# A two-layer feature-interaction kernel (CIN): bursts of a whole chunk, with layer 1's rests shared by VectorE and GpSimd

## The chip, the cores and the metric

The kernel runs on one core of one Trainium2 chip. The metric is the device time of one execution, in microseconds (us). The kernel before takes 1641.11 us, the median of 3 runs (1640.89 to 1641.81).

## What is computed

x has 1024 samples of 64 fields with 32 entries each. Both layers sum over all pairs of a field of x and a field of a second operand (layer 1: x itself; layer 2: half of layer 1's output). Cut to what matters:

```python
def _cin_layer(x0, hidden, W, b, n_fields, h_prev):
    Wr = W.reshape(W.shape[0], n_fields, h_prev)
    z = jnp.einsum('ofh,bef,beh->boe', Wr, x0, hidden) + b[:, None]
    return jax.nn.relu(z)
z1 = _cin_layer(x0, x0, W1, b1, F, F)             # 128 outputs from 64 x 64 pairs
direct1, nxt = (z1[:, :H1, :], z1[:, H1:, :])     # 64 go out, 64 go on
z2 = _cin_layer(x0, hidden1, W2, b2, F, H1)       # 64 outputs from 64 x 64 pairs
y = jnp.sum(jnp.concatenate([direct1, z2], axis=1), axis=-1)
```

## The kernel before, in words

The 32768 columns (samples x entries) are worked through in 32 chunks of 1024. A **tile** is 128 partitions x 1024 columns of products: a row of x with one rotation of its fields ("fine") times a row with a coarser rotation ("coarse"). A **group** is four tiles with the same coarse rows. A chunk has 4 groups of layer 1 (16 tiles; index q, 128 groups in all) and 8 groups of layer 2 (32 tiles; index g, 256 groups in all). Layer 1 needs each unordered pair once only, so it has half as many tiles.

The path of one **layer 1 group** (from q = 6 on): the coarse row is fetched by DMA into `x_coarse` (SBUF); ScalarE copies it into `coarse_ps` (PSUM, two buffers; `copy1`, L871); VectorE multiplies it with four fine rows of `x_fine` in one instruction of 128x4096 (`group1`, L556) and writes `pairs1` (2 groups deep). ScalarE rounds each tile to the reduced matmul type, into `high1` (`round_high`, L896; HIGHS = 6 tiles deep). GpSimd makes the **rest** of each tile, `low1 = pairs1 - high1` (`rest`, L497), in the place of the tile itself. TensorE does for each tile and each half of its columns high x w_hi, high x w_lo (L718), and, after the four highs of the group, rest x w_hi (L727). Both inputs of a rest, `pairs1` and `high1`, lie in SBUF; of a product of VectorE one input (`x_fine`) lies in SBUF and one (`coarse_ps`) in PSUM.

The path of one **layer 2 group**: layer 1's second half (`h_base`) is rotated by DMA on SBUF into `h_coarse` (`rotate_hidden`, issued by SP; HC = 3 deep), copied by ScalarE into `coarse_ps` (`copy2`, L884), multiplied by VectorE (`group2`, L578) into `pairs2` (3 groups deep) and taken by TensorE in full fp32 (L748, 16 matmul records a group). Of every second group GpSimd makes the fourth tile (`help2`, L513), from `x_fine` and `h_coarse`, both in SBUF; VectorE's instruction then has 3072 columns in place of 4096. `is_helped` says which; the last 11 groups are helped as well.

Beside these there are, for each chunk, the squares of the fields (ScalarE L839, L841; GpSimd's rest of them, L490; one matmul for each half chunk, L680), the ReLUs with their sums (ScalarE L907, L923, L936; VectorE `reduce1` L585 and `reduce2` L594), and, every 8 chunks, a transpose and a store (`turn`, `copy_out`, `store`).

The order of the work is written out by hand on each engine, in steps k of half a chunk: 2 groups of layer 1, then the 4 groups of layer 2 that `burst2` gives (LAG = 10 groups behind). VectorE has the same order (`vector_order`), shifted by one group of layer 2. The first 6 groups of layer 1 are done whole in fp32 (`whole1`, L703), out of chunk 0's `x_fine`, whose first rows SP fetches first; TensorE begins with WARM = 3 matmuls on zeros (L764) and two shifts of the first row (`shift_rows`, L660).

Of the kernel before, what the change touches and what calls it, by code (L numbers as in the profile page):

```python
# [6 lines left out]
O1 = 2 * H1  # L7
# [10 lines left out]
NA = 4  # L18
# [3 lines left out]

NQ = NCH * L1G
NG = NCH * L2G
LAG = 10
LAST_K = (NG - 1 + LAG) // 4
# [4 lines left out]
HIGHS = 6  # L31
PAIRS2 = 3
XC = 2
HC = 3
# [10 lines left out]
WARM = 3  # L45
# [4 lines left out]
def burst2(k):  # L50

    return [g for g in range(4 * k - LAG, 4 * k - LAG + 4) if 0 <= g < NG]


def part2(k, j):

    return [g for g in burst2(k) if (g + LAG) % 4 == j]


def vector_order():  # L60


    for q in (*range(WHOLE - 1), WHOLE, WHOLE - 1):
        yield 1, q
    yield 2, 0
    yield 2, 1
    yield 1, WHOLE + 1
    for j in range(3):
        for g in part2(FIRST_K - 1, j):
            yield 2, g  # L70
    for k in range(FIRST_K, LAST_K + 2):
        if 2 * k < NQ:
            yield 1, 2 * k
            yield 1, 2 * k + 1
        for g in part2(k - 1, 3):
            yield 2, g
        for j in range(3):
            for g in part2(k, j):
                yield 2, g
# [22 lines left out]
def is_helped(g):  # L102
    return g % 2 == 1 or g > 2 * NQ - LAG - 2


def helped(g):
    return sum(is_helped(k) for k in range(g + 1))
# [15 lines left out]
def cin_program(nc, xT, w1t, w2t, small, y):  # L123
# [7 lines left out]
    with ctx:  # L131
# [52 lines left out]
        first_rows = sem("first_rows")  # L184
# [20 lines left out]
        lo_made = sem("lo_made")  # L205
        shift_zero = sem("shift_zero")
# [95 lines left out]

        @block.sync
        def _(sp):
            def load_fine(c, a, n):
# [8 lines left out]
                if c >= FINE and a + n == NA:  # L314

                    sp.wait_ge(helped_made, helped((c - FINE) * L2G + L2G - 1))
# [20 lines left out]
            def rotate_hidden(last):  # L337
# [15 lines left out]
                if last >= 0:  # L353
                    sp.wait_ge(copied, copies(seq2(last)))
                    if is_helped(last):
                        sp.wait_ge(helped_made, helped(last))
# [20 lines left out]
            def load_first(a):  # L377
                for u in range(2):
                    sp.dma_start(x_fine[F * u:F * u + F, 0, a],
                                 x_rows(xT, 2 * a + u, 0)).then_inc(first_rows if a + u == 0 else first_fine[a], 16)  # L380
# [4 lines left out]
            for a in range(NA):  # L385
                load_first(a)
                load_w1(0, a)
# [20 lines left out]
            rotate_hidden(2)  # L408
            rotate_hidden(3)
            rotate_hidden(4)  # L410
            load_coarse(10)
            load_coarse(11)
            for k in range(FIRST_K, LAST_K + 2):
                for g in part2(k - 1, 3):
                    rotate_hidden(g)
                for g in part2(k, 0):
                    rotate_hidden(g)
                if k % 2 == 0:
                    load_fine(k // 2 + 1, 0, 2)
                    load_fine(k // 2 + 1, 2, 1)  # L420
                if 2 * k == NQ:
                    rotate_last()
                load_coarse(2 * k + 4)
                for g in part2(k, 2):
                    rotate_hidden(g)
                load_coarse(2 * k + 5)
                for g in part2(k, 1):
                    rotate_hidden(g)
                if k % 2 == 0:
                    load_fine(k // 2 + 1, 3, 1)  # L430
                if k % (2 * GRP) == 5 and k > 5:
                    store(k // (2 * GRP) - 1)
# [9 lines left out]
        def _(pool):  # L442
# [41 lines left out]
            def square_rests(k):  # L484

                n = k - 2 * FIRST_SQ
                if n < 0 or 2 * k >= NQ:
                    return
                pool.wait_ge(squares_made, 2 * FIRST_SQ + n + 1)
# [4 lines left out]
            def rest(q, a):  # L494
                t = (q - WHOLE) * NA + a
# [4 lines left out]
            def help2(g):  # L500
                if not is_helped(g):
                    return
# [10 lines left out]
                nc.gpsimd.tensor_tensor(products2(g)[:, NA - 1], x_fine[:, (g // L2G) % FINE, NA - 1],  # L513
                                        coarse, ALU.mult).then_inc(helped_made, 1)

            for k in range(FIRST_K - 1, LAST_K + 2):
                square_rests(k)
                for a in range(NA + 1):
                    if a == 2 and k < FIRST_K:
                        help2(1)  # L520
                    if a == NA and k < FIRST_K:
                        help1(7)
                    if a == 2 and k >= FIRST_K:
                        for g in part2(k - 1, 3):
                            help2(g)
                    if a < NA and 2 * k < NQ:
                        rest(2 * k, a)
                if 2 * k < NQ:
                    for a in range(NA):
                        rest(2 * k + 1, a)  # L530
                for j in range(3):
                    for g in part2(k, j):
                        help2(g)

        @block.vector
        def _(dve):
# [9 lines left out]
            def group1(q):  # L546
# [6 lines left out]
                elif q > 6:  # L553
                    dve.wait_ge(tiles1_used, (q - PAIRS1 + 1) * NA)
                n = NA - (q in HELPED1)
                nc.vector.tensor_tensor(products1(q)[:, 0:n], x_fine[:, c % FINE, 0:n], spread(s, n),  # L556
                                        ALU.mult).then_inc(pairs_made, 1)
# [7 lines left out]
            def group2(g):  # L565
# [11 lines left out]
                n = NA - is_helped(g)  # L577
# [23 lines left out]
            dve.wait_ge(first_rows, 16)  # L601
            for a in range(NA):
                dve.wait_ge(first_fine[a], 32 if a else 16)
                if a == 0:
                    dve.wait_ge(shifted, 1)
                tile1(0, a)
                sum_weights(a)
                if a == 0:
                    dve.wait_ge(shifted, 2)
# [14 lines left out]
            for a in range(NA - 1):  # L624
                tile1(5, a)

            dve.wait_ge(diag_hi_made, 1)
            nc.vector.tensor_tensor(diag_r[SQ:2 * SQ, :], diag[SQ:2 * SQ, :], y_sb[SQ:2 * SQ, 0:O1],
                                    ALU.subtract).then_inc(diag_lo_made, 1)
# [4 lines left out]
            for j in range(3):  # L634
                for g in part2(FIRST_K - 1, j):
                    group2(g)
            for k in range(FIRST_K, LAST_K + 2):
                if 2 * k < NQ:
                    group1(2 * k)
                    group1(2 * k + 1)  # L640
                for g in part2(k - 1, 3):
                    group2(g)
                for g in part2(k, 0):
                    group2(g)
                if k % 2 == 0 and k <= 2 * NCH:
                    reduce1(k // 2 - 1)
                for g in part2(k, 1):
                    group2(g)
                if k % 2 == 1 and k >= 5:
                    reduce2((k - 5) // 2)  # L650
                for g in part2(k, 2):
                    group2(g)

        @block.tensor
        def _(pe):
            def shift_rows(q):

                pe.wait_ge(shift_made, q + 1)
                for h in range(2):
                    mm = nc.tensor.matmul(coarse_ps[:, q, h * HALF:(h + 1) * HALF], shifts[q],  # L660
                                          x_fine[:, 0, 0, h * HALF:(h + 1) * HALF], start=True, stop=True)
                mm.then_inc(shifted, 1)
# [9 lines left out]
            def split_squares1(c, h):  # L672
# [6 lines left out]
                pe.wait_ge(squares_lo_made, 2 * (c - FIRST_SQ) + h + 1)  # L679
                nc.tensor.matmul(z1[:, h, :], diag_r[0:3 * SQ, :], squares[0:3 * SQ, :],  # L680
# [27 lines left out]
            def group1(q):  # L708
                k = q % L1G
                if q == WHOLE:  # L710
                    pe.wait_ge(w1_lo_made, L1G)

                for a in range(NA):
                    t = (q - WHOLE) * NA + a
                    pe.wait_ge(hi_made, t + 1)
                    for h in range(2):
                        for w in (w1_hi, w1_lo):
                            mm = nc.tensor.matmul(z1[:, h, :], w[:, k * NA + a, :],  # L718
                                                  high1[:, t % HIGHS, h * HALF:(h + 1) * HALF],
                                                  start=(q >= L1G * FIRST_SQ and k == 0 and a == 0 and h == 1  # L720
                                                         and w is w1_hi), stop=False)
                    mm.then_inc(highs_used, 1)
                for a in range(NA):
                    t = (q - WHOLE) * NA + a
                    pe.wait_ge(lo_made, t + 1)
                    for h in range(2):
                        mm = nc.tensor.matmul(z1[:, h, :], w1_hi[:, k * NA + a, :],  # L727
                                              low1[:, q % PAIRS1, a, h * HALF:(h + 1) * HALF],
                                              start=False, stop=(k == L1G - 1 and a == NA - 1))
                    mm.then_inc(tiles1_used, 1)  # L730

            def group2(g):
# [11 lines left out]
                for a in range(NA):  # L744
                    if a == NA - 1 and is_helped(g):
# [326 lines left out]
```

## Time and profile before

| | us |
|---|---|
| median of 3 runs | 1641.11 |
| the profiled execution's own time | 1640.32 |
| its span, first to last instruction | 1638.5 |
| TensorE (PE) busy | 1632.9 (100%) |
| VectorE (DVE) busy | 1565.5 (96%) |
| GpSimd (POOL) busy | 1554.9 (95%) |
| ScalarE (ACT) busy | 1175.1 (72%) |

The span leaves out 1.8 us of the execution's own time, which lie around it. PE's busy time is the union of pipelined records: a record of 0.39 us can stand every 0.23 us, so the distance between starts, and not the mean duration, is what an instruction costs there. PEld is the loading of weights, which runs beside PE. "Idle before, releaser" is the time for which an engine stood still just before the instruction, and what it waited for.

### The profile page before, as it was taken

The numbers are of one execution on the slowest core, as the hardware profiler recorded it, in microseconds if no ns is written. First come the engines' busy times: TensorE is split into PE (matmuls) and PEld (weight loads), VectorE is DVE, ScalarE is ACT, GpSimd is POOL, SyncE is SP. The second block draws the span as 40 slices with busy tenths as digits, with TensorE's granted clock in tenths as the row PEclk, the third lists the DMA queues.
The fourth block names the chain that finished last, engine by engine and source line by source line (L and its number), as shares of the span: only waits on it lengthen the run. The fifth ranks groups of instructions, "written<-read, shape, count | busy, mean of one in ns | idle before, by whom it ended". The sixth has DMA issues, their size and how long they took to land.

```text
span 1638.5 us, 19932 instructions
## 1 busy us (share of the span) xinstructions
PE 1632.9 (100%) x7210; PEld 867.9 (53%) x7210; DVE 1565.5 (96%) x469; ACT 1175.1 (72%) x1323; POOL 1554.9 (95%) x706
## 2 busy tenths in 40 slices
PE   9999999999999999999999999999999999999998
PEld 4454554555545545555455455554554555545542
DVE  7999999999999999999999999999999999999977
ACT  4777777777777777776777777777777777677752
POOL 3899999999999999999999999999999999999984
PEclk9999999999999999999999999999999999999999
DMA  9876656766657766567665676666666656766433
GB/s 226 205 180 155 166 137 150 176 152 161 149 143 170 167 162 150 138 157 180 155 161 137 154 179 146 166 147 149 167 163 163 147 140 162 179 156 155 116 76 82
DMA packets 78115, 254.89 MB, mean 156 GB/s; under 512 B 14976, under 2 KB 15872, under 8 KB 77888
## 3 DMA queue, kind: packets, MB, share of 16 engines
q1 hardware_dynamic: 77736, 253.52, 65.0%
q8 instruction: 56, 0.92, 0.3%
q14 instruction: 43, 0.35, 0.1%
q10 hardware_dynamic: 280, 0.10, 0.0%
HBM read 135.60 MB, written 0.52 MB: 83 GB/s over the span
## 4 chain that ended last, share of the span: by engine, by line
PE 100%; DVE 0%; ACT 0%; issue 0%; DVEq 0%
PE z L748 54%; PE z L718 27%; PE z L727 14%; PE z L703 3%; PE z L680 2%; PE coarse_ps L764 0%; PE coarse_ps L660 0%; PE z L668 0%; DVE pairs L599 0%; ACT relus L936 0%; DVE sums L594 0%; PE z L803 0%; DVEq L131 0%; PE z L758 0%; PE z L757 0%
## 5 line engine op out<-in xcount | busy, mean ns | idle before, releaser
L497 POOL TENSOR_TENSOR low<-pairs,high 128x1024 fp32r<-128x1024 f32 x488 | 1155.7, 2389 | 33.6 <-ACT high L896 33.5
L578 DVE TENSOR_TENSOR pairs<-x_fine,coarse_ps 128x3072 f32<-128x3072 f32 (+1 forms) x256 | 977.6, 3860 | 9.0 <-PE z L748 8.6
L748 PE MATMUL z<-pairs,w 128*64 128x512 f32 x4096 | 892.6, 594 | 0.0
L896 ACT ACTIVATE high<-pairs 128x1024 fp32r<-128x1024 f32 x488 | 501.1, 1051 | 277.7 <-DVE pairs L556 177.2
L748 PEld LDWEIGHTS z<-pairs,w 128*64 128x64 f32 x4096 | 288.7, 137 | 571.0 <-issue 570.4
L556 DVE TENSOR_TENSOR pairs<-x_fine,coarse_ps 128x4096 f32<-128x4096 f32 (+1 forms) x123 | 541.1, 4401 | 41.4 <-PE z L727 40.0
L718 PE MATMUL z<-high,w_lo 128*128 128x512 f32 x976 | 380.6, 390 | 0.0
L718 PE MATMUL z<-high,w_hi 128*128 128x512 f32 x976 | 380.5, 390 | 0.0
L513 POOL TENSOR_TENSOR pairs<-x_fine,h_coarse 128x1024 f32<-128x1024 f32 x125 | 298.1, 2385 | 5.9 <-PE z L748 5.9
L884 ACT ACTIVATE coarse_ps<-h_coarse 128x1024 f32<-128x1024 f32 x217 | 220.9, 1018 | 78.4 <-DMA h_coarse<-h_base 65.7
L727 PE MATMUL z<-low,w_hi 128*128 128x512 f32 x976 | 241.2, 389 | 0.0
L718 PEld LDWEIGHTS z<-high,w_lo 128*128 128x128 f32 x976 | 183.4, 188 | 39.4
L727 PEld LDWEIGHTS z<-low,w_hi 128*128 128x128 f32 x976 | 183.1, 188 | 38.3 <-POOL low L497 0.4
L718 PEld LDWEIGHTS z<-high,w_hi 128*128 128x128 f32 x976 | 183.3, 188 | 37.3 <-issue 0.8
L871 ACT ACTIVATE coarse_ps<-x_coarse 128x1024 f32<-128x1024 f32 x122 | 123.3, 1010 | 4.8 <-DMA x_coarse<-xT 2.4
L841 ACT ACTIVATE squares<-x_fine 32x512 fp32r<-32x512 f32 x180 | 112.5, 625 | 1.4
L490 POOL TENSOR_TENSOR squares<-relus,squares 32x512 fp32r<-32x512 f32 x60 | 76.3, 1271 | 0.0
L907 ACT ACTIVATE h_base<-z,small_sb 64x1024 f32<-64x1024 f32 x64 | 71.0, 1110 | 2.6 <-PE z L703 1.0
L936 ACT ACTIVATE relus<-z,small_sb 128x512 f32<-128x512 f32 (+1 forms) x33 | 22.1, 674 | 55.5 <-PE z L748 55.5
L923 ACT ACTIVATE relus<-z,small_sb 64x512 f32<-64x512 f32 x64 | 43.1, 674 | 0.4
L703 PE MATMUL z<-pairs 128*128 128x512 f32 x96 | 41.7, 594 | 0.0
L839 ACT ACTIVATE relus<-x_fine 32x512 f32<-32x512 f32 x60 | 37.2, 619 | 0.2 <-DMA x_fine<-xT 0.2
(51 smaller groups left out, 271.2 us busy)
## 6 DMA issues: line engine op xcount, KB each, us to landing
h_coarse<-h_base SPq DMA_DIRECT2D x434, 256.0 KB, 4.3
x_coarse<-xT SPq DMA_DIRECT2D x246, 256.0 KB, 6.8
x_fine<-xT SPq DMA_DIRECT2D x128, 256.0 KB, 7.1
x_fine<-xT SPq DMA_DIRECT2D x64, 512.0 KB, 6.7
pairs<-h_base SPq DMA_DIRECT2D x14, 256.0 KB, 5.0
pairs<-w1t SPq DMA_DIRECT2D x8, 256.0 KB, 8.5
w<-w2t SPq DMA_DIRECT2D x1, 1024.0 KB, 18.1
h_coarse<-xT SPq DMA_DIRECT2D x3, 256.0 KB, 14.5
```

Source lines behind the costliest of these rows:

```text
L497: nc.gpsimd.tensor_tensor(low1[:, q % PAIRS1, a], pairs1[:, q % PAIRS1, a], high1[:, t % HIGHS].bitcast(fp32), ALU.subtract).then_inc(lo_m ...
L513: nc.gpsimd.tensor_tensor(products2(g)[:, NA - 1], x_fine[:, (g // L2G) % FINE, NA - 1], coarse, ALU.mult).then_inc(helped_made, 1)
L556: nc.vector.tensor_tensor(products1(q)[:, 0:n], x_fine[:, c % FINE, 0:n], spread(s, n), ALU.mult).then_inc(pairs_made, 1)
L578: nc.vector.tensor_tensor(products2(g)[:, 0:n], x_fine[:, c % FINE, 0:n], spread(s, n), ALU.mult).then_inc(pairs_made, 1)
L703: mm = nc.tensor.matmul(z1_of(c)[:, h, :], weights(k, 0)[:, a], products1(q)[:, a, h * HALF:(h + 1) * HALF], start=False, stop=(k == L1G - ...
L718: mm = nc.tensor.matmul(z1[:, h, :], w[:, k * NA + a, :], high1[:, t % HIGHS, h * HALF:(h + 1) * HALF], start=(q >= L1G * FIRST_SQ and k = ...
L727: mm = nc.tensor.matmul(z1[:, h, :], w1_hi[:, k * NA + a, :], low1[:, q % PAIRS1, a, h * HALF:(h + 1) * HALF], start=False, stop=(k == L1G ...
L748: mm = nc.tensor.matmul(z2[F * h:F * h + F, c % 2], w2[:, NA * b + a, :], products2(g)[:, a, h * HALF:(h + 1) * HALF], start=(b == 0 and a ...
L841: sq = nc.scalar.activation(squares[SQ * r:SQ * r + SQ, :], x, ACT.Square)
L871: nc.scalar.activation(coarse_ps[:, s % 2], coarse_rows(q), ACT.Copy).then_inc(copied, 1)
L884: nc.scalar.activation(coarse_ps[:, s % 2], source, ACT.Copy).then_inc(copied, 1)
L896: nc.scalar.activation(high1[:, t % HIGHS], pairs1[:, q % PAIRS1, a], ACT.Copy).then_inc(hi_made, 1)
```

## The change

The unit of the order becomes a chunk in place of half a chunk: 4 groups of layer 1 (chunk c), then 8 groups of layer 2 (chunk c - 1), on all engines. In the L1 part VectorE makes its products in two instructions of 2048 columns each, and then 1 or 2 rests itself: 7 of a chunk's 16, from chunk 2 on. In the L2 part GpSimd makes 0 to 3 tiles of a group, 10 or 11 of a chunk's 32. TensorE takes the tiles of layer 1 by twos: two highs, their two rests. `high1` becomes 5 deep, `h_coarse` 4. At the start the first row of x comes in halves, from two queues, WARM is 2, and a small subtraction (`diag_r`) goes from VectorE to GpSimd. The core of the diff ("..." marks what is left out):

```diff
-HIGHS = 6
+HIGHS = 5
-HC = 3
+HC = 4
-WARM = 3
+WARM = 2
...
 def burst2(k):
-    return [g for g in range(4 * k - LAG, 4 * k - LAG + 4) if 0 <= g < NG]
+    return ((), (), range(0, 2), range(2, L2G))[k]
+FIRST_C, LAST_C = FIRST_K // 2, NCH
+def groups1(c):
+    return range(L1G * c, L1G * c + L1G) if c < NCH else ()
+def groups2(c):
+    return range(L2G * (c - 1), L2G * c)
+def order1(q):
+    return (1, 2, 3, 0) if q % L1G == L1G - 1 else (0, 1, 2, 3)
+def vector_rests(q):
+    return ((0,), (0, 1), (0, 1), (1, 2))[q % L1G] if q >= L1G * FIRST_C else ()
...
-def is_helped(g):
-    return g % 2 == 1 or g > 2 * NQ - LAG - 2
+HELP = (1, 0, 1, 1, 1, 2, 1, 3, 1, 0, 2, 1, 1, 2, 1, 3)
+def help_of(g):
+    if g < L2G:
+        return int(g % 2 == 1 or g == 0)
+    return HELP[g % len(HELP)] if g < LAST_G else 1
...
+        def first_tile(engine, u):
+            for h in range(2):
+                engine.dma_start(x_fine[F * u:F * u + F, 0, 0, h * HALF:(h + 1) * HALF],
+                                 xT[u:u + F, h * HALF:(h + 1) * HALF]).then_inc(first_rows[h], 16)
...
@@ SP @@
+            for c in range(FIRST_C, LAST_C + 1):
+                if c == NCH:
+                    rotate_last()
+                for n, q in enumerate(groups1(c)):
+                    load_coarse(q + XC)
+                    if n == 1:
+                        for g in range(L2G * c - HC, L2G * c):
+                            rotate_hidden(g - L2G)
+                        load_fine(c + 1, 0, 2)
+                        load_fine(c + 1, 2, 1)
+                        load_fine(c + 1, 3, 1)
+                for g in range(L2G * (c - 1), L2G * c - HC):
+                    rotate_hidden(g)
...
@@ GpSimd @@
+            def rest(q, i):
+                t, a = (q - WHOLE) * NA + i, order1(q)[i]
+                if a in vector_rests(q):
+                    return
                 pool.wait_ge(hi_made, t + 1)
                 nc.gpsimd.tensor_tensor(low1[:, q % PAIRS1, a], pairs1[:, q % PAIRS1, a],
                                         high1[:, t % HIGHS].bitcast(fp32), ALU.subtract).then_inc(lo_made, 1)
...
+                for a in range(NA - help_of(g), NA):
+                    nc.gpsimd.tensor_tensor(products2(g)[:, a], x_fine[:, (g // L2G) % FINE, a],
+                                            coarse, ALU.mult).then_inc(helped_made, 1)
+            for c in range(FIRST_C, LAST_C + 1):
+                for n, q in enumerate(groups1(c)):
+                    for i in range(NA):
+                        rest(q, i)
+                    if n == 2:
+                        square_rests(c, 1)
+                for g in groups2(c):
+                    help2(g)
+                square_rests(c + 1, 0)
...
@@ VectorE @@
+                for a in (0, 2):
+                    old = q - PAIRS1
+                    dve.wait_ge(tiles1_used, old * NA + 1 + max(order1(old).index(b) for b in (a, a + 1)))
+                    nc.vector.tensor_tensor(products1(q)[:, a:a + 2], x_fine[:, c % FINE, a:a + 2], spread(s, 2),
+                                            ALU.mult).then_inc(pairs_made if a else halves_made, 1)
+            def rest(q, a):
+                t = (q - WHOLE) * NA + order1(q).index(a)
+                dve.wait_ge(hi_made, t + 1)
+                nc.vector.tensor_tensor(low1[:, q % PAIRS1, a], pairs1[:, q % PAIRS1, a],
+                                        high1[:, t % HIGHS].bitcast(fp32), ALU.subtract).then_inc(vector_lo_made, 1)
...
-                n = NA - is_helped(g)
+                n = NA - help_of(g)
...
+            for c in range(FIRST_C, LAST_C + 1):
+                for n, q in enumerate(groups1(c)):
+                    group1(q)
+                    for a in vector_rests(q):
+                        rest(q, a)
+                    if n == 1:
+                        reduce2(c - 2)
+                for p, g in enumerate(groups2(c)):
+                    group2(g)
+                    if p == 3 and c < NCH:
+                        reduce1(c)
...
@@ TensorE @@
+            for c in range(FIRST_C, LAST_C + 1):
+                for n, q in enumerate(groups1(c)):
+                    if n == 0:
+                        split_squares1(c, 0)
+                    if n == 3:
+                        split_squares1(c, 1)
+                    group1(q)
+                if c % GRP == 1 and c > 1:
+                    turn(c // GRP - 1)
+                for g in groups2(c):
+                    group2(g)
...
@@ ScalarE @@
                 if t >= HIGHS:
-                    act.wait_ge(lo_made, t - HIGHS + 1)
+                    old, j = WHOLE + (t - HIGHS) // NA, (t - HIGHS) % NA
+                    if order1(old)[j] in vector_rests(old):
+                        act.wait_ge(vector_lo_made, rests_made(old, j, True))
+                    else:
+                        act.wait_ge(lo_made, rests_made(old, j, False))
                     act.wait_ge(highs_used, t - HIGHS + 1)
```

## Rows read from the trace of the kernel before

**Rows 1.** The page: busy time, share of the span and instructions of each engine.

```profile
PE 1632.9 (100%) x7210; PEld 867.9 (53%) x7210; DVE 1565.5 (96%) x469; ACT 1175.1 (72%) x1323; POOL 1554.9 (95%) x706
```

**Rows 2.** Busy time by stretch: start, one chunk in the middle, end.

```profile
core 0: us, PE busy (x) PEld busy (x) DVE busy (x) ACT busy (x) POOL busy (x), PEclk, DMA share, GB/s
0.00:71.00 71.00, 69.55 (x200) 33.07 (x201) 57.68 (x35) 39.01 (x46) 41.39 (x36) 1.00 0.91 219
...
802.97:853.43 50.46, 50.46 (x228) 27.27 (x228) 49.07 (x14) 37.48 (x43) 49.59 (x23) 1.00 0.67 157
...
1585.00:1638.50 53.50, 49.31 (x229) 16.36 (x227) 38.28 (x15) 15.65 (x19) 26.61 (x12) 0.98 0.34 81
```

**Rows 3.** The chain that ended last, in order of time, within one chunk (start, us, what).

```profile
803.04 13.88 PE z L748 x64
816.92 0.43 PE z L680
817.36 3.66 PE z L718 x16
821.01 1.81 PE z L727 x8
822.83 3.63 PE z L718 x16
826.45 1.81 PE z L727 x8
828.27 13.88 PE z L748 x64
```

**Rows 4.** The same view at the end of the kernel.

```profile
1585.51 48.24 PE z L748 x224
```

**Rows 5.** Groups of instructions by line, shapes kept apart.

```profile
L497 POOL TENSOR_TENSOR low<-pairs,high 128x1024 fp32r<-128x1024 f32 x488 | 1155.7, 2389 | 33.6 <-ACT high L896 33.5
L556 DVE TENSOR_TENSOR pairs<-x_fine,coarse_ps 128x4096 f32<-128x4096 f32 x121 | 534.4, 4418 | 40.0 <-PE z L727 40.0
L578 DVE TENSOR_TENSOR pairs<-x_fine,coarse_ps 128x3072 f32<-128x3072 f32 x133 | 444.8, 3347 | 8.8 <-PE z L748 8.6
L513 POOL TENSOR_TENSOR pairs<-x_fine,h_coarse 128x1024 f32<-128x1024 f32 x125 | 298.1, 2385 | 5.9 <-PE z L748 5.9
L562 DVE TENSOR_TENSOR pairs<-x_fine,coarse_ps 128x1024 f32<-128x1024 f32 x19 | 22.2, 1216 | 10.3 <-PE coarse_ps L660 6.2 <-PE z L703 3.2 <-ACT coarse_ps L868 0.8
L540 DVE TENSOR_TENSOR pairs<-pairs 128x256 f32<-128x256 f32 x4 | 1.7, 418 | 0.0
```

**Rows 6.** Timeline of DVE within that chunk.

```profile
803.15 4.42 DVE L556 TENSOR_TENSOR pairs<-x_fine,coarse_ps 128x4096 f32<-128x4096 f32 x1 [0.69 <-PE z L727]
807.49 10.94 DVE L578 TENSOR_TENSOR pairs<-x_fine,coarse_ps 128x3072 f32<-128x3072 f32 x3
818.35 0.68 DVE L594 TENSOR_REDUCE sums<-relus 128x16 f32<-128x512 f32 x1
818.94 4.41 DVE L578 TENSOR_TENSOR pairs<-x_fine,coarse_ps 128x4096 f32<-128x4096 f32 x1
823.27 4.41 DVE L556 TENSOR_TENSOR pairs<-x_fine,coarse_ps 128x4096 f32<-128x4096 f32 x1
```

**Rows 7.** Timeline of POOL, one half chunk.

```profile
803.40 1.27 POOL L490 TENSOR_TENSOR squares<-relus,squares 32x512 fp32r<-32x512 f32 x1
804.64 4.72 POOL L497 TENSOR_TENSOR low<-pairs,high 128x1024 fp32r<-128x1024 f32 x2
809.33 2.37 POOL L513 TENSOR_TENSOR pairs<-x_fine,h_coarse 128x1024 f32<-128x1024 f32 x1
811.66 11.83 POOL L497 TENSOR_TENSOR low<-pairs,high 128x1024 fp32r<-128x1024 f32 x5
```

**Rows 8.** Timeline of the start, all engines.

```profile
0.73 1.24 SPq L379 DMA_DIRECT2D x_fine<-xT  x2
...
1.45 4.29 PE L764 MATMUL coarse_ps<-pairs 128*128 128x512 f32 x6 [1.45 <-DVE pairs L599]
...
5.58 3.60 PE L660 MATMUL coarse_ps<-x_fine,y_sb 128*128 128x512 f32 x8
...
16.68 0.42 DVE L540 TENSOR_TENSOR pairs<-pairs 128x256 f32<-128x256 f32 x1
...
17.36 2.10 POOL L460 TENSOR_TENSOR pairs<-pairs 128x256 f32<-128x256 f32 x3 [13.03 <-DMA pairs<-w1t]
```

More of the change, by code:

```diff
@@ L711, in group1 @@
                     pe.wait_ge(w1_lo_made, L1G)
[L713 to L730, printed above, removed]
+                if k == 0:
+                    pe.wait_ge(direct_made, q // L1G)
+                    pe.wait_ge(hidden_made, 2 * (q // L1G))
@@ new lines, in group1 @@
+                n = 2 if q >= L1G * FIRST_C else NA
+                for first in range(0, NA, n):
+                    for i in range(first, first + n):
+                        t, a = (q - WHOLE) * NA + i, order1(q)[i]
+                        pe.wait_ge(hi_made, t + 1)
+                        for h in range(2):
+                            for w in (w1_hi, w1_lo):
+                                mm = nc.tensor.matmul(z1[:, h, :], w[:, k * NA + a, :],
+                                                      high1[:, t % HIGHS, h * HALF:(h + 1) * HALF],
+                                                      start=(q >= L1G * FIRST_SQ and k == 0 and a == 0 and h == 1
+                                                             and w is w1_hi), stop=False)
+                        mm.then_inc(highs_used, 1)
+                    for i in range(first, first + n):
+                        a = order1(q)[i]
+                        if a in vector_rests(q):
+                            pe.wait_ge(vector_lo_made, rests_made(q, i, True))
+                        else:
+                            pe.wait_ge(lo_made, rests_made(q, i, False))
+                        for h in range(2):
+                            mm = nc.tensor.matmul(z1[:, h, :], w1_hi[:, k * NA + a, :],
+                                                  low1[:, q % PAIRS1, a, h * HALF:(h + 1) * HALF],
+                                                  start=False, stop=(k == L1G - 1 and i == NA - 1))
+                        mm.then_inc(tiles1_used, 1)
@@ L794, in _ @@
                 for g in burst2(k):
+                    group2(g)
+            for c in range(FIRST_C, LAST_C + 1):
+                for n, q in enumerate(groups1(c)):
[4 more added lines that the diff above has]
+                    group1(q)
+                if c % GRP == 1 and c > 1:
+                    turn(c // GRP - 1)
+                for g in groups2(c):
                     group2(g)
@@ L971, in _ @@
             copy2(2)
-            upper_square(7)
             round_high(7, 0)
@@ new lines, in _ @@
+            for c in range(FIRST_C, LAST_C + 1):
+                g2 = groups2(c)
+                if c == NCH:
+                    read_z2(c - 2)
+                for n, q in enumerate(groups1(c)):
+                    for i in range(NA):
+                        if order1(q)[i] == 0 and n == L1G - 1:
+                            upper_square(q)
+                        round_high(q, i)
+                        if n == 1 and i == 1:
+                            read_z2(c - 2)
+                        if n == 2 and i == 1:
+                            copy2(g2[0])
+                    if n < 2:
+                        copy1(q + 2)
+                    if n == 2:
+                        split_square(c, 1)
+                    if n == 3:
+                        copy2(g2[1])
+                for p in range(2, L2G):
+                    copy2(g2[p])
+                    if p == 2 and c % GRP == 1 and c > 1:
+                        copy_out(c // GRP - 1)
+                    if p == 4 and c < NCH:
+                        read_direct(c)
+                if c < NCH:
+                    read_hidden(c)
+                if c + 1 < NCH:
+                    copy1(L1G * (c + 1))
+                    split_square(c + 1, 0)
+                    copy1(L1G * (c + 1) + 1)
+                elif c < LAST_C:
+                    for g in groups2(c + 1)[0:2]:
+                        copy2(g)
```

300 lines of the change are left out of this document (113 added, 187 removed).

## The prediction

> **What bounds the kernel now.** I read the page's busy line first [rows 1]: TensorE is busy for 1632.9 of 1638.5 us, VectorE for 96% and GpSimd for 95%. A busy TensorE proves little by itself, so I read the chain of waits in order of time [rows 3]: within a chunk it holds nothing but TensorE. Layer 2's 64 matmuls take 13.88 us, the squares' matmul 0.43, a layer 1 group 3.66 + 1.81 or 3.63 + 1.81. Two such rounds are a chunk of 50.46 us, and in it TensorE is busy for 50.46 [rows 2]. So TensorE's own pace is the bound, and the others only have to stay under it. They do, barely: VectorE is busy for 49.07 us of a chunk, GpSimd for 49.59. VectorE's 1.4 us of room shows as a wait of 0.69 us, twice a chunk, for TensorE to free `pairs1` [rows 6]. The granted clock is 1.00, the higher level (2.4 GHz), in the middle of the kernel and should stay there.
>
> A change can win only what TensorE loses between matmuls, and it can lose much as soon as another engine needs over 50.46 us a chunk.
>
> **TensorE's part.** Nothing is removed from it but one warm-up matmul; the matmuls of the 32 chunks are the same. What goes is every second switch between the layers. From [rows 3, 4]: the squares' matmul after layer 2 takes 0.43 us where its neighbours take 3.63 / 16 = 0.23 (0.20 more); the first layer 1 group takes 0.03 more than the second; a layer 2 stretch of 64 takes 13.88 where the last 224 in a row run at 48.24 / 224 = 0.215 each, so 13.78 (0.10 more). One switch pair costs 0.33 us if the squares' 0.20 is due to the switch, 0.13 if it is that matmul's own. One pair less a chunk gives 4 to 10 us in all; I take 7. By twos in place of fours, highs and rests alternate twice as often; between L718 and L727 the chain shows no gap, so I cost that at nothing, bounded by the 0.03 above, 2 more a group, 8 us at the worst.
>
> **VectorE's part.** Cost here is the distance between starts. A 4096 product takes 823.27 - 818.94 = 4.33 us. The three instructions from 807.49 to 818.35 take 10.86, one of them a 4096: (10.86 - 4.33) / 2 = 3.265 for a 3072 [rows 6]. So a tile costs 1.065 us and an instruction 0.07 beside; a reduce 0.59. Before: 8 x 4.33 + 4 x 3.265 + 2 x 0.59 = 48.9 us a chunk (49.07 in [rows 2]). After, at the same rates: 8 products of 2048 at 2.20 = 17.6; 7 rests at 1.135 = 7.9; layer 2's 32 - 10.5 = 21.5 tiles in 8 instructions, 22.9 + 0.6 = 23.5; reduces 1.2. Sum 50.2 us. VectorE's room is gone: it needs what TensorE needs, before anything disturbs it. The moved `diag_r` subtraction is one instruction on each side, hidden under the fp32 matmuls of chunk 1.
>
> **GpSimd's part.** It makes 9 rests and 10.5 tiles in place of 16 and 4: 19.5 x 2.36 (11.83 / 5, [rows 7]) + 2 x 1.24 = 48.5 us a chunk, against 49.7 before. Room 2 us.
>
> **The price that the trace doesn't show.** Each of VectorE's 7 rests reads two operands that both lie in SBUF, `pairs1` and `high1`. Every big instruction of VectorE before reads one from SBUF and one from PSUM [rows 5], and beside those GpSimd runs undisturbed: its two-input tiles take 2.385 to 2.389 us on the mean of 613 instructions, and VectorE's 4096 keeps 4.42. The only two-SBUF instructions of VectorE that the rows show, the four of L540, fall where GpSimd does nothing (the last at 16.68 to 17.10, GpSimd's next at 17.36 [rows 8]). So no row has both engines fetching second operands at once. What the rows do show is GpSimd's rate: 2.36 us for 1024 columns of two SBUF inputs, 2.2 times VectorE's 1.065. If that is a read path that its two inputs share, and VectorE's second SBUF input needs it too, nothing is left over on it.
>
> The bounds: at the low end the rests overlap freely, 50.2 us for VectorE and 50.2 for TensorE (a gain below nothing is excluded: nothing in a rest speeds another instruction). At the high end every rest waits for a whole GpSimd instruction, 7 x 2.36 = 16.5, so 66.7 us a chunk. In between, if the two only exclude one another, the path's own sum is 48.5 + 7 x 1.065 = 56.0 us. VectorE's side gives the same: GpSimd has 9 x 2.36 + 1.24 = 22.5 us in an L1 part of some 32, so a rest finds it busy 7 times in 10 and waits half an instruction, 7 x 0.7 x 1.18 = 5.8, and 50.2 + 5.8 = 56.0. I take 56.0: both ways give it, and the row nearest to a two-SBUF VectorE instruction beside GpSimd is GpSimd's own two-SBUF row at 2.2 times the price, not the PSUM ones.
>
> By the Trainium skill, "SBUF — State Buffer", section "Who interferes with whom", a VectorE instruction with two SBUF inputs contends with a GpSimd instruction that reads SBUF, and the one that comes second is blocked for the whole of the first. No run here shows it yet; by it the sum would be the 56.0 us or more, without it 50.2.
>
> **The sum.** VectorE's rests begin with chunk 2: 30 chunks x (56.0 - 50.46) = 166 us. The start: the warm-up ends at 5.74 us and the first shift starts at 5.58 [rows 8]; one warm-up less and a first row in halves from two queues (the two issues take 1.24 us on SP now) move it at most 1 us forward; I take 1, and the small load now queued behind two DMAs on ScalarE's queue is not needed before the squares at about 9 us. The end is TensorE's 14 groups of layer 2 in a row [rows 4], 16 after, with VectorE at 3.3 us a group against 3.45: nothing. TensorE's 7 us are off the path then. 1640.3 (the profiled execution, 0.8 under the median) + 166 - 1 = 1805 us.
>
> ScalarE has 37.5 us in 50.46 [rows 2] and gets no new work. SP moves its rotations past the coarse and fine loads; with a fourth `h_coarse` they are asked for four groups ahead, 14 us: nothing.
>
> **Rivals.**
> 1. *The rests overlap freely.* For: VectorE's and GpSimd's present streams don't touch each other [rows 5]; then VectorE at 50.2 stays level with TensorE at 50.46 - 0.25. Against: no row has two SBUF inputs on both. Time: 1640.3 - 7 - 1 = 1632. This is the case on the other side; it decides at 0.26 us of wait a chunk, 0.04 a rest.
> 2. *Contention at half the price*, the path being shared piece by piece because GpSimd leaves gaps: 2.8 us more a chunk in place of 5.5, 1640 + 83 = 1723.
> 3. *The change doesn't keep TensorE fed, without contention.* In the L1 part TensorE needs 4 x 5.45 + 0.3 = 22 us, VectorE 17.6 + 7.9 + 0.6 = 26; it has to enter 4 us ahead, and `pairs1` (2 groups) and 5 highs let it be 2 products and 2 rests ahead, 11 us. So this should hold; but with no slack in VectorE each small wait counts. 0.5 to 1 us a chunk: 1632 + 15 to 30, 1647 to 1662.
>
> **Numbers.** Exclusion at about 56 us a chunk 0.40 (its own range 1770 to 1890), half price 0.13, rival 3 0.05, freely overlapping 0.34, and 0.08 for a cancelling of small gain and small waits within 0.2% (3.3 us, about what a measurement can tell). The time is the likeliest's, 1805. The range takes in rival 1, for without it over 3 in 10 would be left out: 1630, a little under its 1632, to 1885, where each rest waits half an instruction every time (7 x 1.18 = 8.3, 30 x 8.0 = 241). Above that only the high end lies. Cases of both signs hold most of the chance. Faster 0.34, same 0.08, slower 0.58.
>
> **What would show it.** Right: VectorE's rest group (128x1024, two SBUF inputs) has a mean well over 1.2 us or idle time ahead of it, GpSimd's rests a mean over 2.39; VectorE is near 100% and TensorE shows waits on `low1` and `pairs1` in the L1 parts; a chunk takes about 56 us. Wrong: the rests take 1.2 us each beside GpSimd's 2.39, TensorE stays at 100% and a chunk takes 50.2: rival 1. TensorE idle with both rates unchanged: rival 3. Layer 2's 128 matmuls of a chunk should take 27.6 to 27.7 us in every case.

## The result, and the profile after

The changed kernel takes 2285.46 us (median of 4 runs, 2284.83 to 2286.2) against 1641.38 us for the kernel before (4 runs): a ratio of 1.3927, 95% interval 1.3909 to 1.3944. It is 644 us slower, where 165 us were forecast and the range ended at 1885 us.

The page's busy line after, beside [rows 1]:

```profile
PE 1824.3 (80%) x7208; PEld 954.9 (42%) x7208; DVE 2239.2 (98%) x799; ACT 1190.4 (52%) x1323; POOL 1574.0 (69%) x692
```

TensorE has fallen from 100% to 80%, GpSimd from 95% to 69%, and VectorE stands at 98%. VectorE is the bound. One chunk, the answer to the middle row of [rows 2]:

```profile
1112.99:1184.10 71.11, 53.25 (x216) 27.08 (x215) 69.89 (x25) 35.92 (x40) 51.27 (x22) 0.89 0.43 102
```

A chunk takes 71.1 us in place of 50.46. The columns are PE, PEld, DVE, ACT and POOL busy, then the granted clock. That clock is now 0.89 on the mean. In this chunk it fell to the lower level (1.2 GHz) at 1127.3 us, when TensorE had stood still since 1125.0, in a wait of 9.85 us for VectorE. TensorE's busy time is 191 us longer than before, but it is not what sets the end: VectorE stands still for only 43 of 2282 us.

Groups of instructions, shapes kept apart, beside [rows 5]:

```profile
L608 DVE TENSOR_TENSOR low<-pairs,high 128x1024 fp32r<-128x1024 f32 x210 | 884.1, 4242 | 0.0
L531 POOL TENSOR_TENSOR low<-pairs,high 128x1024 fp32r<-128x1024 f32 x278 | 658.0, 2389 | 278.5 <-ACT high L969 278.5
L602 DVE TENSOR_TENSOR pairs<-x_fine,coarse_ps 128x2048 f32<-128x2048 f32 x240 | 536.8, 2276 | 2.1
L522 POOL TENSOR_TENSOR squares<-relus,squares 32x512 fp32r<-32x512 f32 x60 | 134.1, 2235 | 2.6 <-ACT squares L907 2.6
```

VectorE's products cost what the sum said (2.276 us for 2048, less 0.08 of overlap), and GpSimd's rests have kept their 2389 ns. VectorE's rests are what grew: a mean of 4.24 us where one alone takes 1.21. (4.242 - 1.207) x 210 = 637 us, against 644 us of added time. The same line, min / median / max in ns:

```profile
L608 DVE TENSOR_TENSOR low<-pairs,high x210: 1207/1422/13850, 90.5 to 2203.4; 128x1024 fp32r<-128x1024 f32 x105
```

A wait of 12.6 us is no wait for one GpSimd instruction of 2.36. The two timelines of the same stretch, first VectorE's, then GpSimd's, show what it waited for:

```profile
1112.99 2.35 DVE L608 TENSOR_TENSOR low<-pairs,high 128x1024 fp32r<-128x1024 f32 x2
1115.27 4.47 DVE L602 TENSOR_TENSOR pairs<-x_fine,coarse_ps 128x2048 f32<-128x2048 f32 x2
1119.66 15.18 DVE L608 TENSOR_TENSOR low<-pairs,high 128x1024 fp32r<-128x1024 f32 x2
1134.76 9.87 DVE L630 TENSOR_TENSOR pairs<-x_fine,coarse_ps 128x3072 f32<-128x3072 f32 x3
```

```profile
1115.25 4.74 POOL L531 TENSOR_TENSOR low<-pairs,high 128x1024 fp32r<-128x1024 f32 x2 [9.39 <-ACT high L969]
1119.94 2.26 POOL L522 TENSOR_TENSOR squares<-relus,squares 32x512 fp32r<-32x512 f32 x1
1122.17 4.70 POOL L531 TENSOR_TENSOR low<-pairs,high 128x1024 fp32r<-128x1024 f32 x2
1126.83 2.33 POOL L548 TENSOR_TENSOR pairs<-x_fine,h_base 128x1024 f32<-128x1024 f32 x1
1129.13 4.63 POOL L548 TENSOR_TENSOR pairs<-x_fine,h_coarse 128x1024 f32<-128x1024 f32 x2
1144.92 2.38 POOL L548 TENSOR_TENSOR pairs<-x_fine,h_coarse 128x1024 f32<-128x1024 f32 x1 [11.16 <-PE z L812]
```

At 1112.99 GpSimd is idle and two rests take 1.2 us each. At 1119.66 one rest gets in within 0.2 us, ahead of the squares' rest (L522), which becomes 1.0 us longer (2.26 us; 1.27 in [rows 7]). The next, in the queue from 1121.00, passes five boundaries between GpSimd instructions, rests and layer 2 tiles alike, and ends at 1134.84: 1.08 us after GpSimd's back-to-back run ends at 1133.76. Of the 210 rests 59 took over 8 us, two of the seven in a chunk, and each of these ended so, 1.1 us behind a run; while it was queued, 3 to 5 GpSimd instructions began and ended. During none of the other 151 did one begin and end; 90 of them took under 1.3 us.

The chain of waits has 57% of the span on VectorE and 15% on TensorE, where within a chunk TensorE had all of it before [rows 3]; another 24% is "issue", of which the pieces looked at lie inside stretched rests.

### The profile page after: what moved, and what is told of

Its sections match the earlier page's. It is cut to its first block, busy times and chain, and to the rows that moved or that the text cites. A ratio compares the mean times of both kernels' runs of the same rounds, so it can differ in the third digit from the quotient of the medians.

```text
span 2282.1 us, 20342 instructions
## 1 busy us (share of the span) xinstructions
PE 1824.3 (80%) x7208; PEld 954.9 (42%) x7208; DVE 2239.2 (98%) x799; ACT 1190.4 (52%) x1323; POOL 1574.0 (69%) x692
## 4 chain that ended last, share of the span: by engine, by line
DVE 57%; issue 24%; PE 15%; ACT 2%; POOL 1%; DMA 0%; DVEq 0%; ACTq 0%; SPq 0%; POOLq 0%
DVE pairs L602 23%; DVE low L608 18%; DVE pairs L630 15%; PE z L812 10%; PE z L779 2%; PE z L758 2%; PE z L791 2%; ACT h_base L980 1%; DVE sums L646 1%; ACT coarse_ps L937 1%; POOL pairs L548 1%; DVE sums L637 1%; DMA x_fine<-xT 0%; PE coarse_ps L714 0%; PE z L722 0%
## 5 line engine op out<-in xcount | busy, mean ns | idle before, releaser
L548 POOL TENSOR_TENSOR pairs<-x_fine,h_coarse 128x1024 f32<-128x1024 f32 x289 | 679.3, 2376 | 382.3 <-PE z L812 382.3
L608 DVE TENSOR_TENSOR low<-pairs,high 128x1024 fp32r<-128x1024 f32 x210 | 884.1, 4242 | 0.0
L531 POOL TENSOR_TENSOR low<-pairs,high 128x1024 fp32r<-128x1024 f32 x278 | 658.0, 2389 | 278.5 <-ACT high L969 278.5
L630 DVE TENSOR_TENSOR pairs<-x_fine,coarse_ps 128x3072 f32<-128x3072 f32 (+3 forms) x256 | 766.5, 3042 | 14.3 <-PE z L812 10.6
L791 PE MATMUL z<-low,w_hi 128*128 128x512 f32 x976 | 356.7, 471 | 406.2 <-DVE low L608 333.0
L602 DVE TENSOR_TENSOR pairs<-x_fine,coarse_ps 128x2048 f32<-128x2048 f32 x240 | 536.8, 2276 | 2.1
L779 PE MATMUL z<-high,w_hi 128*128 128x512 f32 x976 | 438.1, 449 | 0.0
L779 PE MATMUL z<-high,w_lo 128*128 128x512 f32 x976 | 433.8, 444 | 0.0
L522 POOL TENSOR_TENSOR squares<-relus,squares 32x512 fp32r<-32x512 f32 x60 | 134.1, 2235 | 2.6 <-ACT squares L907 2.6
L548 POOL TENSOR_TENSOR pairs<-x_fine,h_base 128x1024 f32<-128x1024 f32 x32 | 74.6, 2333 | 1.3 <-issue 1.3
L980 ACT ACTIVATE h_base<-z,small_sb 64x1024 f32<-64x1024 f32 x64 | 71.1, 1111 | 1.6
```

The source lines that it names most:

```text
L522: nc.gpsimd.tensor_tensor(squares[0:SQ, :], whole_squares[0:SQ, :], squares[0:SQ, :].bitcast(fp32), ALU.subtract).then_inc(squares_lo_made, 1)
L531: nc.gpsimd.tensor_tensor(low1[:, q % PAIRS1, a], pairs1[:, q % PAIRS1, a], high1[:, t % HIGHS].bitcast(fp32), ALU.subtract).then_inc(lo_m ...
L548: nc.gpsimd.tensor_tensor(products2(g)[:, a], x_fine[:, (g // L2G) % FINE, a], coarse, ALU.mult).then_inc(helped_made, 1)
L602: nc.vector.tensor_tensor(products1(q)[:, a:a + 2], x_fine[:, c % FINE, a:a + 2], spread(s, 2), ALU.mult).then_inc(pairs_made if a else ha ...
L608: nc.vector.tensor_tensor(low1[:, q % PAIRS1, a], pairs1[:, q % PAIRS1, a], high1[:, t % HIGHS].bitcast(fp32), ALU.subtract).then_inc(vect ...
L630: nc.vector.tensor_tensor(products2(g)[:, 0:n], x_fine[:, c % FINE, 0:n], spread(s, n), ALU.mult).then_inc(pairs_made, 1)
```

## The experiments

Ratios are against runs of the kernel before on the same chip; each time is a median. In e1, e1b and g1 VectorE's rests subtract the coarse row in place of the high, so their outputs are not the reference's; the amount of work is the same.

| run | what differs | us | ratio (95%) |
|---|---|---|---|
| e1_psum_operand | after; VectorE's rests with one input in PSUM | 1741.26 | 1.061 (1.0595 to 1.0625) |
| e1b_psum_operand_copy_later | the same, with the copy that waited moved later | 1681.82 | 1.0248 (1.0231 to 1.0265) |
| g1_deeper_highs | e1b with 6 highs, 3 h_coarse | 1699.33 | 1.0354 (1.0337 to 1.0371) |
| e2_pool_gaps | after; GpSimd waits for its own last instruction | 1889.57 | 1.1513 (1.1492 to 1.1534) |
| g8_gap_per_group | the same, once a group | 1871.21 | 1.1404 (1.1381 to 1.1426) |
| f4_pool_narrow | after; a tiny GpSimd instruction after each | 2086.87 | 1.2716 (1.269 to 1.2741) |
| e3_no_vector_rests | bursts, all rests on GpSimd | 2113.8 | 1.288 (1.2856 to 1.2903) |
| f1_probe_two_sbuf | before; 60 tiny two-SBUF additions | 2079.96 | 1.2674 (1.2644 to 1.2703) |
| f2_probe_one_sbuf | before; 60 tiny one-input sums | 1640.99 | 0.9997 (0.9987 to 1.0008) |
| g10_before_gaps | before; GpSimd's gaps | 1701.86 | 1.0372 (1.0351 to 1.0392) |
| g11_before_gaps_probe | before; gaps and the 60 additions | 1702.75 | 1.0377 (1.0356 to 1.0398) |
| e4_start_only | before; the start part alone | 1641.03 | 0.9999 (0.999 to 1.0008) |

**1. Take the second SBUF input away.**

```diff
-high1[:, t % HIGHS].bitcast(fp32), ALU.subtract).then_inc(vector_lo_made, 1)
+coarse_ps[:, seq1(q) % 2], ALU.subtract).then_inc(vector_lo_made, 1)
...
+wait_rests(act, vector_lo_made, s)   # in copy1 and copy2: the buffer's rests must be done
```

> The changed kernel, but each rest of VectorE subtracts the coarse row in PSUM in place of high1 in SBUF, so that only one of its inputs lies in SBUF (the values of these rests are then not the reference's; ScalarE's next copy into that buffer waits for the rests). Theory 1, two SBUF inputs are what costs: the rests take 1.2 us in place of the mean 4.24, VectorE needs about 50.2 us a chunk, TensorE is near 100% again, 1630 to 1665 us. Rival, the bursts themselves starve TensorE (GpSimd and TensorE wait for VectorE's order): still over 2000 us. If it is PE-bound, the switch saving of 4 to 10 us can be read.

1741.26 us: 544 of the 644 us are gone. The line of the rests, min / median / max:

```profile
L615 DVE TENSOR_TENSOR low<-pairs,coarse_ps x210: 1209/1215/1223, 90.5 to 1673.1; 128x1024 fp32r<-128x1024 f32 x105
```

Same count, same length, same order, same writes: one input lies elsewhere (and ScalarE has one more wait, which can't shorten a rest), and no rest is stretched. The time was still above 1665 us, so neither theory had the whole. The waits named a part: ScalarE stood 75.9 us (30 times, 2.5 each) for VectorE's rests ahead of a copy, a wait that the experiment itself had brought in. So the copy was moved:

```diff
-                        if n == 2 and i == 1:
+                        if n == 3 and i == 1:
                             copy2(g2[0])
```

> As e1_psum_operand, but ScalarE's first copy for layer 2, which in that kernel waited for VectorE's rests and stood ahead of two roundings (2.5 us a chunk), comes four roundings later. Theory 2a: most of the 100 us that e1 still had over the kernel before were made by that wait of the experiment itself: 1640 to 1675 us. Rival 2b: the order in bursts is itself short of lead (5 highs, 2 groups), 1700 to 1745 us.

1681.82 us, 7 us above the band of 2a and 18 under that of 2b: 60 of the 100 us were the experiment's own, 40 remain. TensorE in one chunk of it (start, us, instruction, count):

```profile
998.26 27.69 PE L819 MATMUL z<-pairs,w 128*64 128x512 f32 x128
1025.88 0.50 PE L742 MATMUL z<-squares,diag_r 96*128 96x512 f32 x1
1026.22 0.40 PE L786 MATMUL z<-high,w_hi 128*128 128x512 f32 x1
...
1042.85 0.40 PE L742 MATMUL z<-squares,diag_r 96*128 96x512 f32 x1
1043.08 0.40 PE L786 MATMUL z<-high,w_hi 128*128 128x512 f32 x1
...
1049.27 0.73 PE L798 MATMUL z<-low,w_hi 128*128 128x512 f32 x2 [0.96 <-POOL low L538]
1049.94 27.69 PE L819 MATMUL z<-pairs,w 128*64 128x512 f32 x128
```

The same view of the kernel before:

```profile
801.07 1.98 PE L727 MATMUL z<-low,w_hi 128*128 128x512 f32 x8
802.97 13.95 PE L748 MATMUL z<-pairs,w 128*64 128x512 f32 x64
816.85 0.50 PE L680 MATMUL z<-squares,diag_r 96*128 96x512 f32 x1
817.20 0.40 PE L718 MATMUL z<-high,w_hi 128*128 128x512 f32 x1
...
820.85 1.98 PE L727 MATMUL z<-low,w_hi 128*128 128x512 f32 x8
822.66 0.39 PE L718 MATMUL z<-high,w_hi 128*128 128x512 f32 x1
```

Here the switch saving can be read, from start to start; the forecast bounded it at 0.13 to 0.33 us a chunk. The squares' matmul takes 1043.08 - 1042.85 = 0.23 us inside the L1 part and 0.34 behind layer 2, in both kernels: 0.11 for the switch. Layer 2's 128 matmuls take 1025.88 - 998.26 = 27.62 us where two stretches of 13.88 stood: 0.14. Together 0.25 us a chunk, 7 to 8 us in all. In the kernel before, the last rests ahead of layer 2 take 1.90 us and other rests 1.81; if one such 0.09 a chunk goes too, it is 0.34 us, 10 in all, but in e1b a wait stands at that place and hides it. (The 0.43 us of [rows 3] is from end to end and holds this 0.09.) The saving doesn't show in the time, since the chunk is 1049.94 - 998.26 = 51.68 us long: TensorE waits at the end of the L1 part for rests, behind VectorE, which is busy for 1609.2 of 1680.2 us.

**2. Is it the lead of the highs?**

```diff
-HIGHS = 5
+HIGHS = 6
-HC = 4
+HC = 3
```

> As e1b_psum_operand_copy_later (1681.8 us), with 6 buffers of highs and 3 of h_coarse, as the kernel before has them, in place of 5 and 4. Theory 2c: the 40 us that the bursts cost even without contention come from the lead of 5 highs: 1645 to 1670 us, and ScalarE's waits for TensorE to free a high go. Rival: they come from the order of the products themselves, 1675 to 1690 us, or the third-less rotation buffer costs more, over 1690 us.

1699.33 us, 17 slower than e1b, with a new wait: 

```profile
ACT coarse_ps L959 <- DMA h_coarse<-h_base: 121.1, 49, 7.6
```

ScalarE now waits for rotations, so the fourth rotation buffer is needed once layer 2's eight groups come in one burst. The two were changed together, so what a sixth high alone would do stays open. The expected band of 1645 to 1670 us was missed.

**3. What does a rest wait for?** GpSimd's stream was given a "drained boundary" after each instruction, a point at which GpSimd issues the next one only when the last has signalled its completion:

```diff
+            def drained():
+                if last:
+                    pool.wait_ge(*last)      # the semaphore and count of GpSimd's own last instruction
...
+                drained()
                 pool.wait_ge(hi_made, t + 1)
```

> The changed kernel, but in the loop over chunks each GpSimd instruction waits for the completion of the one before it on GpSimd, so that its stream has a gap of some tenths of a us between instructions. Theory 1a, VectorE's rest gets in only when GpSimd's back-to-back run has ended (a wait of up to 12.7 us in the trace): with gaps it waits for one instruction at most, the longest rest is under 3.6 us, 70 to 85% of the added time goes, 1750 to 1900 us. Rival 1b, a rest is simply the later in the queue while GpSimd has work issued: no change, 2250 to 2350 us.

1889.57 us: 396 of the 644 us go by adding waits to GpSimd. The rests' line:

```profile
L623 DVE TENSOR_TENSOR low<-pairs,high x210: 1208/2400/3427, 91.8 to 1818.8; 128x1024 fp32r<-128x1024 f32 x105
```

The longest is 3.43 us, one GpSimd instruction and the rest itself, and during none of the 210 did a GpSimd instruction begin and end. Their mean is 2.28 us, so they lose (2.279 - 1.208) x 210 = 225 us, 7.5 a chunk or 1.07 each: about half an instruction every time, as the upper end of the forecast's range had it (1.18 each, 8.3 a chunk). A chunk costs (1889.57 - 1641.26) / 30 = 8.3 us more than before, so 58.7. That this meets the forecast's 58.5 is in part luck, as it holds a loss beside the rests' 7.5, and e1b shows that the order in bursts has one. The rule of half an instruction holds in this kernel, and not in the changed one.

> The changed kernel with GpSimd's wait for its own last instruction only once a group (ahead of a group's first rest or first tile) in place of ahead of each instruction. If a drained boundary is what lets VectorE in, its rest now waits for at most 3 GpSimd instructions, 7 us, and the time lies between e2_pool_gaps and the changed kernel: 1900 to 2100 us. If the number of boundaries doesn't matter: about 1890 or 2285 us.

1871.21 us, below both bounds and better than a gap everywhere; the longest rest is 3.47 us, not 7. One drained boundary per group is enough, and VectorE also got in at a boundary just ahead of the drained one (GpSimd's instruction at 1026.17 took 3.34 us).

> The changed kernel with a tiny GpSimd addition on 32 partitions x 16 after each of GpSimd's full rests and tiles in the loop, without a wait for the one before it. In the trace of after, a rest of VectorE gets in ahead of the squares' rest, GpSimd's one instruction on 32 partitions. Theory 3a: any such narrow instruction opens the way: the longest rest is under 4 us, 1850 to 1950 us. Theory 3b: it was something else about the squares' rest: the rests still wait up to 12 us, 2290 to 2400 us.

2086.87 us: neither theory. The narrow instruction (0.21 us, one more after each full one; it waits for the narrow one before it, which comes ahead of the full one) opens the way at some places and not at others. 30 of the 210 rests took over 8 us, where 59 did in the changed kernel, such as:

```profile
1001.76 12.36 DVE L623 TENSOR_TENSOR low<-pairs,high 128x1024 fp32r<-128x1024 f32 x1
```

That rest passed four narrow instructions and the squares' rest, and got in ahead of the last of the run. So width is not the rule. GpSimd's next full instruction had to wait 5.91 us for a high there. In the cases read closely, VectorE got in where GpSimd stood still, waited for itself, or had its next instruction but one not ready; with one exception (at 1165.8 in the changed kernel, where the high had been ready 0.8 us before). What exactly opens a boundary stays open; that a back-to-back run has closed ones doesn't.

**4. The same in the kernel before, with nothing but a probe.** In each half chunk one addition of 128x16, both inputs in SBUF; the control is a sum over the same 128x16.

```diff
                 for g in part2(k, 0):
                     group2(g)
+                    if 2 * k < NQ:
+                        nc.vector.tensor_tensor(probe[:, 0:16], ident[:, 0:16], ident[:, 16:32], ALU.add)
```

> The kernel before with one tiny VectorE addition of 128x16, both inputs in SBUF, in each half chunk after VectorE's second group of layer 2 (60 in all, some 0.1 us each by the 418 ns of 128x256). Theory 1a: it waits until GpSimd's back-to-back run ends, which at that place is about 10 to 13 us away, against VectorE's room of 0.7 us: 60 x 10 to 12, 2200 to 2400 us. The forecast's rule (a wait of at most one GpSimd instruction, half of one on the mean): 60 x (1.2 + 0.1 - 0.7), 1660 to 1690 us. No contention: 1641 to 1646 us.

> The control to the probe: at the same place a sum over 128x16 with its one input in SBUF. Both theories: no wait, VectorE's 0.7 us of room hides 0.1 to 0.2 us each, 1640 to 1646 us. If this is slow too, the place of the probe costs and not its inputs.

2079.96 and 1640.99 us. Sixty additions of 16 columns cost 438 us; sixty sums at the same place, 0.16 us each, cost nothing. The estimate was at least 120 us too high: the additions took 7.56 us on the mean, not 10 to 12. A likely reason is that a stopped VectorE soon starves GpSimd and so shortens its run: GpSimd now waited 472 us for highs, where it was 33.5 [rows 5]. VectorE's line, then GpSimd's:

```profile
1026.87 7.23 DVE L648 TENSOR_TENSOR probe<-ident 128x16 f32<-128x16 f32 x1
```

```profile
1022.29 11.77 POOL L498 TENSOR_TENSOR low<-pairs,high 128x1024 fp32r<-128x1024 f32 x5
```

The addition ends at 1034.10, GpSimd's run at 1034.06. Then the same with the gaps, against the gaps alone:

> The kernel before with GpSimd's wait for its own last instruction ahead of each one in the loop. e2_pool_gaps showed gaps of 0.17 us; 22 of them are 3.7 us a chunk, on a GpSimd that is busy for 49.6 of 50.46 us: 53.3 us a chunk, 1640 + 30 x 2.9 = 1727 us, 1700 to 1745.

> The same with the tiny two-SBUF VectorE addition of f1_probe_two_sbuf in each half chunk. Theory 1a: with a drained boundary after each GpSimd instruction the addition waits for one instruction at most (under 2.6 us, mean 1.2): 0 to 60 us over g10_before_gaps, where the same 60 additions cost 438 us without the gaps. Rival: still over 300 us more than g10_before_gaps.

1701.86 and 1702.75 us: with drained boundaries the sixty additions cost 0.9 us where they had cost 438.

```profile
L663 DVE TENSOR_TENSOR probe<-ident x60: 382/1040/1765, 85.5 to 1633.9; 128x16 f32<-128x16 f32 x60
```

The longest of them is 1.8 us, where the probe without gaps had a median of 7.8 and a maximum of 12.4. The price of the gaps themselves, 60 us, was put at 86, for 0.17 us ahead of each of 22 instructions. That gap stands only ahead of a chunk's four layer 2 tiles; between rests it is smaller (GpSimd in g11):

```profile
816.12 2.39 POOL L529 TENSOR_TENSOR pairs<-x_fine,h_coarse 128x1024 f32<-128x1024 f32 x1 [0.17 <-POOL low L512]
818.59 14.79 POOL L512 TENSOR_TENSOR low<-pairs,high 128x1024 fp32r<-128x1024 f32 x6
```

Six rests take 14.79 us here, 2.47 each, where five took 11.83, 2.37 each [rows 7]: 0.1 us more each. Ahead of a layer 2 tile it is 0.2, the gap of 0.17 and the overlap that goes. 18 x 0.1 + 4 x 0.2 = 2.6 us a chunk on GpSimd's 49.7 makes 52.3, and 30 x (52.3 - 50.46) = 55 us.

**5. The bursts without rests on VectorE.** `vector_rests` returns nothing, `HELP` is 0, 1, 0, 1, ...

> The changed kernel's order in bursts, but all 16 rests of a chunk on GpSimd, and 4 of 32 tiles of layer 2 as before, so VectorE has no instruction with two SBUF inputs. Theory 1: no stretched instruction; GpSimd has 16 x 2.36 + 1.24 = 39 us for an L1 part in which TensorE needs 22, less a lead of 5 highs (12 us): 5 to 6 us more a chunk, 1790 to 1830 us, bounded by GpSimd. Rival (the bursts are the cause of the 645 us): over 2100 us.

2113.8 us, which the rival's bound (over 2100) covers and my sum doesn't. No instruction is stretched, but GpSimd has 16 rests in a row, and in the L2 part that follows it waits for TensorE:

```profile
1019.10 28.23 POOL L531 TENSOR_TENSOR low<-pairs,high 128x1024 fp32r<-128x1024 f32 x12 [1.70 <-ACT high L969]
1047.26 1.27 POOL L522 TENSOR_TENSOR squares<-relus,squares 32x512 fp32r<-32x512 f32 x1
1048.51 9.39 POOL L531 TENSOR_TENSOR low<-pairs,high 128x1024 fp32r<-128x1024 f32 x4
1057.86 2.35 POOL L548 TENSOR_TENSOR pairs<-x_fine,h_coarse 128x1024 f32<-128x1024 f32 x1
1062.42 2.37 POOL L548 TENSOR_TENSOR pairs<-x_fine,h_coarse 128x1024 f32<-128x1024 f32 x1 [2.21 <-PE z L812]
1069.29 2.37 POOL L548 TENSOR_TENSOR pairs<-x_fine,h_coarse 128x1024 f32<-128x1024 f32 x1 [4.50 <-PE z L812]
```

Some 39 us of rests (1019.10 to 1057.86) stand against TensorE's 22, and in the L2 part GpSimd stands still, because it may not run more than three groups ahead. My sum gave it a lead of five highs and counted none of that. A burst of a whole chunk needs the work shared between VectorE and GpSimd; half chunks, interleaved, don't. This 473 us is the price of the order with its natural partner taken away, not a part of the 644.

**6. The start alone.**

> The kernel before with the start part of the change alone (first row in halves from two queues, two warm-up matmuls). The forecast's term: 0 to 1.5 us less than the kernel before, 1640.1 to 1641.4 us. Rival: the two further issues delay the weights' loads on the queue, 0 to 1 us more.

1641.03 us, ratio 0.9999 (0.999 to 1.0008): nothing that can be measured. The first fp32 matmul started at 10.63 us in it, 10.16 before: the first row's second half landed late (TensorE waited 0.73 us for it).

## Why the prediction was wrong

- *TensorE is the bound, VectorE and GpSimd have 1 to 2 us of room.* Held, for the kernel before.
- *TensorE's saving, 4 to 10 us.* In e1b 0.25 us a chunk can be read, 7 to 8 us in all, and up to 0.34 (10 us) with what a wait hides; off the path, as forecast. The forecast put 0.20 of it on the squares' matmul, which has 0.11. Highs and rests by twos cost nothing: in e1b 12 matmuls take 2.72 us, 0.227 each, as in [rows 3].
- *VectorE 50.2 us and GpSimd 48.5 us a chunk, undisturbed.* Held for the single durations: 2.276 us a product, 1.21 a rest alone, 2.389 on GpSimd. GpSimd is busy for 51.3 in the chunk shown, which has 11 of its tiles and not 10.5, and the squares' rests lengthened by 1 us each.
- *A rest's second SBUF input collides with GpSimd.* Held: e1 against the changed kernel, f1 against f2. That the kernel would be slower, with VectorE as its bound, was forecast.
- *What a rest waits for.* **This step failed.** The high end was "every rest waits for a whole GpSimd instruction", 16.5 us a chunk, and the value taken 5.8. Measured: 637 / 30 = 21.2 us a chunk, above the high end, since a rest can wait for a whole run of GpSimd instructions, with the layer 2 tiles at its end. Half an instruction, or a little less, is the price only where GpSimd's stream has drained boundaries (7.5 us a chunk in e2, 6.8 in g8). GpSimd's 19.5 instructions a chunk were read as a sum of time [rows 7]; that the row shows them without a gap (11.83 us for five) was what mattered.
- *The sum of the shared path, 56.0 us.* It was taken as the answer because a second estimate met it, but both rested on the same assumption, that the path is handed over after each instruction.
- *The Trainium skill's rule.* "SBUF — State Buffer", section "Summary: rules for kernel authors": where VectorE has two SBUF inputs and GpSimd reads SBUF, the second to issue is blocked until the first finishes. The trace agrees that it is blocked, and e1 that with only one SBUF input it is not; that the block lasts for one instruction, the trace doesn't bear out: the rest of 13.84 us stood behind instructions of 2.36, five of which had not started when it came.
- *Rival 3, bursts short of lead.* 1647 to 1662 us were given; without contention the bursts came to 1681.8, of which up to 19.9 us (VectorE's waits for ScalarE's copies, which that experiment holds for the rests) may still be the experiment's own. So the rival was real and put too low: 20 to 40 us over the kernel before. It can't be split off in the changed kernel, where VectorE is held up by the rests first.
- *The start, 1 us.* Not seen.

## What to carry to other kernels

Where VectorE and GpSimd both work all the time, an instruction of VectorE with two SBUF inputs can wait until a whole back-to-back run of GpSimd ends, and not only its current instruction; in these kernels 16 columns waited about as long (up to 12.4 us) as 1024 (up to 12.6). Put one input in PSUM (as ScalarE's copies do here), keep such work on GpSimd, or have GpSimd wait for its own last instruction now and then; where VectorE has no such instruction, that wait only costs (60 us in g10). And an engine's total per period says nothing of the wait at a shared resource: count the longest run of its holder without a gap.

## What the runs showed of the hardware that was not expected

- A VectorE addition of 128x16 with both inputs in SBUF took up to 12.4 us beside a GpSimd that runs back to back; with drained boundaries on GpSimd 1.8 us at most.
- Adding waits to GpSimd made the changed kernel 396 to 414 us faster; a wait once a group was 18 us better than one before each instruction.
- Of the two, VectorE starves: GpSimd's instruction after a rest that got in becomes 1.0 us longer (L522, 2.26 in place of 1.27), and 1.1 at the most (3.49 us for a rest of 2.39).
- A matmul on the squares' 96 rows takes 0.11 us more, from start to start, behind layer 2's fp32 matmuls than behind rests (0.34 and 0.23).
